# A GNN kernel: target table stored chunk by chunk in the first stage, two consecutive rows to a partition, and windows of 48 and 24 nodes

## What was changed

The windows are 48 nodes (W) and 24 nodes (W1, in columns that stay 32 apart). In the first stage the edge lists are loaded in two transfers, of 80 and of 3 partitions; the group ranges no longer go through DRAM but are spread over the partitions by a product with ones, and `relative()` runs at chunk 11 and not at the end. The table of target logits holds 12 bf16 values a node (the 4 logits in three parts) and not 24; it is made in front0, four chunks at a time, and stored there, and the wait for its store at the start of edges0 is gone. What the second half of the old table held is worked out again for each group by VectorE: one operation is added to `exponents`. `chunk_view` gives a partition two consecutive rows (`(u p t)`) and not two rows that lie 125 apart (`(u t p)`), in all stages; back0 and back1 pick their columns of the accumulators with a stride of two for it, and ffn1's numbering of nodes is changed to match.

```diff
+W = 48
 NPAD = N + W
 NB = 2
 QB = FULL // NB
+QS = QB // 16 * 16
 H0, D0 = 4, 64
-SUB, W1, ST = 3, 32, 2
+SUB, W1, ST = 3, 24, 2
+WP = 32
 T1 = SUB * ST
 GE1 = P * T1
...
                 def edges(i, n, s_i):
-                    sp.dma_start(st[:, i, :, :], a[n][0:FULL * GE].rearrange("(b q e) -> q b e", q=QB, e=GE))\
-                      .then_inc(s_i, 16)
+                    rows = a[n][0:FULL * GE].rearrange("(b q e) -> q b e", q=QB, e=GE)
+                    sp.dma_start(st[0:QS, i, :, :], rows[0:QS]).then_inc(s_i, 16)
+                    sp.dma_start(st[QS:QB, i, :, :], rows[QS:QB]).then_inc(s_i, 16)
                     sp.dma_start(tailI[:, i, :], a[n][FULL * GE:E].rearrange("(p j) -> p j", j=GT)).then_inc(s_i, 16)
 
                 def store(u, s):
                     sp.wait_ge(s_xnT, u + 1)
                     sp.dma_start(env["xnT_d"][0][:, :, bass.ds(u * CH, CH)], xnT[:, s, :, :]).then_inc(s_sx[s], 16)
                     sp.wait_ge(s_hrow, 2 * u + 2)
-                    rows_dma(sp, tab_v[u], hrow[:, s, :, 0:TAB0], s_st[s])
...
+                def store_dst(n, u0, m):
+                    sp.wait_ge(s_dp, n)
+                    rows_dma(sp, dst_v[:, bass.ds(u0, m), :],
+                             parts[:, 0:2 * m, :, :].rearrange("p (u t) i c -> p u (t i c)", t=2), s_tb)
 
...
                         sp.wait_ge(s_xn, u - 3)
                     load(u, s)
+                    if lo >= 10 and s == 1:
+                        store_dst(u - 5, u - 9, 4)
+                    elif lo == 9:
+                        store_dst(4, 0, 4)
                     if lo == 3:
                         edges(0, "dst", s_dst)
                         sp.dma_start(tailM[:, :], a["dst"][FULL * GE:E].rearrange("(o e) -> o e", o=1)).then_inc(s_dst, 16)
...
                     if lo >= 5:
                         store(u - 5, (s - 5) % 4)
                 chunks_unrolled(sp, step)
+                sp.wait_ge(s_zp, 1)
+                sp.dma_start(env["dst_tab"][N:NPAD, :], zpad[:, :]).then_inc(s_zp, 16)
+                store_dst(20, 16, 4)
                 for u in range(CHUNKS - 5, CHUNKS):
                     store(u, u % 4)
...
                         nc.vector.tensor_reduce(gm[:, :, i], stf[:, 0, :, :], AX.X, op)
                         nc.vector.tensor_reduce(gmt[:, i:i + 1], tailF[:, :], AX.X, op)
-                    v.drain().then_inc(s_mm, 1)
+                    v.drain()
+                    for i in range(2):
+                        for b in range(NB):
+                            last = nc.vector.tensor_scalar(gdiag[:, i, b, :], ident[0:QB, 0:QB], gm[:, b, i:i + 1], None, ALU.mult)
+                    last.then_inc(s_mm, 1)
 
                 def sources():
...
                     v.drain().then_inc(s_px, 1)
 
                 def relative():
-                    v.wait_ge(s_row, 32)
-                    nc.vector.tensor_copy(baseI[:, 0:GROUPS], grow[:, 0, :])
-                    nc.vector.tensor_tensor(out=sp_[:, :], in0=grow[:, 1, :], in1=grow[:, 0, :], op=ALU.subtract)
+                    v.wait_ge(s_row, 1)
+                    nc.vector.tensor_copy(grow[:, :], pR[0:1, 0:GROUPS])
+                    nc.vector.tensor_copy(baseI[:, 0:GROUPS], pR[0:1, 0:GROUPS])
...
+                def split(t0, n, stored):
+                    if stored is not None:
+                        v.wait_ge(s_tb, stored)
+                    left = adst_all[:, bass.ds(t0, n), H0:2 * H0]
+                    for i in range(3):
+                        nc.vector.tensor_copy(parts[:, 0:n, i, :], left)
+                        v.drain()
+                        if i < 2:
+                            nc.vector.tensor_tensor(out=rest[:, i, 0:n, :], in0=left, in1=parts[:, 0:n, i, :], op=ALU.subtract)
+                            v.drain()
+                            left = rest[:, i, 0:n, :]
+                    v.drain().then_inc(s_dp, 4)
 
                 def step(u, s, lo, hi):
...
-                    act.wait_ge(s_mm, 1)
-                    for i in range(2):
-                        act.dma_start(gd[i, 0:FULL].rearrange("(b q o) -> q b o", q=QB, o=1), gm[:, :, i:i + 1])\
-                           .then_inc(s_gd, 16)
-                        act.dma_start(gd[i:i + 1, FULL:GROUPS], gmt[:, i:i + 1]).then_inc(s_gd, 16)
-
-                def ranges_back():
-                    act.wait_ge(s_gd, 64)
-                    act.dma_start(grow[:, :, :], gd.rearrange("(o i) g -> o i g", o=1)).then_inc(s_row, 16)
-                    act.dma_start(gB[:, :], gd[0:1, :].broadcast_to([P, GROUPS])).then_inc(s_row, 16)
 
                 def normalize(u, s, lo):
...
 
+                def ranges():
+                    pe.wait_ge(s_mm, 1)
+                    for i in range(2):
+                        to = pR[:, GROUPS * i:GROUPS * i + GROUPS]
+                        nc.tensor.matmul(to[:, 0:FULL], ones[0:QB, :], gdiag[:, i, :, :].rearrange("q b n -> q (b n)"),
+                                         start=True, stop=True)
+                        last = nc.tensor.matmul(to[:, FULL:GROUPS], ones[0:1, :], gmt[:, i:i + 1], start=True, stop=True)
+                    last.then_inc(s_row, 1)
...
-                        sp.wait_ge(s_dt, 1)
-                        rows_dma(sp, adst[0:N, :].rearrange("(t p) c -> p t c", p=R),
-                                 dpart[:, :, :, :].rearrange("p t i c -> p t (i c)"), s_ad)
-                        sp.wait_ge(s_ad, 48)
 
                     def turned_ahead():
                         for b in range(2):
...
 
                     def step(g, s, lo, hi, k):
-                        if lo == 0:
...
+                        nc.vector.tensor_copy(amr[:, :], pE[0:1, 128:128 + H0]).then_inc(s_amrc, 1)
                         v.wait_ge(s_amb, 1)
...
-                        v.drain()
-                        nc.vector.scalar_tensor_tensor(out=dtab[:, :, 4:8], in0=g_[:, :, :], scalar=0.2, in1=g_[:, :, :],
-                                                       op0=ALU.mult, op1=ALU.max)
-                        v.drain()
-                        rest = dtab[:, :, :]
-                        for i in range(3):
-                            nc.vector.tensor_copy(dpart[:, :, i, :], rest)
-                            v.drain()
-                            if i < 2:
-                                nc.vector.tensor_tensor(out=drest[0:R, i, :, :], in0=rest,
-                                                        in1=dpart[:, :, i, :], op=ALU.subtract)
-                                v.drain()
-                                rest = drest[0:R, i, :, :]
-                        v.drain().then_inc(s_dt, 1)
 
                     def selves():
                         nc.vector.tensor_tensor(out=g_[:, :, :], in0=adst_all[:, :, 0:4], in1=adst_all[:, :, 4:8],
                                                 op=ALU.add)
+                        nc.vector.tensor_tensor(out=dtab[:, :, :], in0=adst_all[:, :, 4:8],
+                                                in1=amb[0:R, :].unsqueeze(1).broadcast_to([R, TILES, H0]), op=ALU.add)
                         v.drain()
                         nc.vector.scalar_tensor_tensor(out=pself[:, :, :], in0=g_[:, :, :], scalar=0.2, in1=g_[:, :, :],
                                                        op0=ALU.mult, op1=ALU.max)
+                        nc.vector.scalar_tensor_tensor(out=dtab[:, :, :], in0=dtab[:, :, :], scalar=0.2, in1=dtab[:, :, :],
+                                                       op0=ALU.mult, op1=ALU.max)
...
                         v.wait_ge(s_E, g + 1)
                         nc.vector.tensor_reduce(
-                            lg[:, :, :], pE[:, 0:24 * GT].rearrange("p (j i c) -> p j c i", i=3, c=8), AX.X,
+                            lg[:, :, :], pE[:, 0:3 * H0 * GT].rearrange("p (j i c) -> p j c i", i=3, c=H0), AX.X,
                             ALU.add).then_inc(s_lg, 1)
                         v.drain()
-                        nc.vector.tensor_tensor(out=ee[:, 0, :, :], in0=rows[:, s, :, C:C + H0], in1=lg[:, :, 0:H0],
-                                                op=ALU.add)
+                        nc.vector.tensor_tensor(out=ee[:, 0, :, :], in0=rows[:, s, :, C:C + H0], in1=lg[:, :, :], op=ALU.add)
+                        nc.vector.tensor_tensor(out=ee[:, 1, :, :], in0=lg[:, :, :],
+                                                in1=amb[:, :].unsqueeze(1).broadcast_to([P, GT, H0]), op=ALU.add)
                         v.drain()
-                        nc.vector.scalar_tensor_tensor(out=ee[:, 1, :, :], in0=ee[:, 0, :, :], scalar=0.2,
-                                                       in1=ee[:, 0, :, :], op0=ALU.mult, op1=ALU.max)
+                        nc.vector.scalar_tensor_tensor(out=ee[:, 2:4, :, :], in0=ee[:, 0:2, :, :], scalar=0.2,
+                                                       in1=ee[:, 0:2, :, :], op0=ALU.mult, op1=ALU.max)
                         v.drain()
```

(108 more changed lines are left out.)

62 lines of the change are left out of this document (29 added, 33 removed).

## What the kernel has to compute

```python
src = concatenate([_s, _d, _loop]); dst = concatenate([_d, _s, _loop]); both ordered by dst
xn = layernorm(x)
# layer 0, graph attention
h = (xn @ W).reshape(N, 4, 64)
e = leaky_relu(a_src[src] + a_dst[dst], 0.2)
alpha = softmax of e over the edges of each target
gnn0 = segment_sum(h[src] * alpha, dst) + bias
x = x + gnn0 + mix0(xn);  x = x + ffn0(layernorm(x))
# layer 1, messages with edge weights
w = silu(edge_attr_8 @ fc_w1) @ fc_w2
agg = segment_sum(products of w, edge_attr_4, y[src], dst)
x = x + gnn1(agg) + mix1(layernorm(x));  x = x + ffn1(layernorm(x))   # ffn1 keeps the top half of the nodes
```

## Where the time went without the edit

| | us |
|---|---|
| median of 3 runs | 4487.38 |
| lowest, highest | 4485.12, 4509.43 |
| the profiled execution's own time | 4493.23 |
| its span | 4491.3 |

### Its profile

How to read it: one execution, slowest core, us unless ns; L and a number is a source line. 1 busy time by engine, 2 the same in 40 slices (tenths; PEclk the granted TensorE clock), 3 DMA queues, 4 the chain that set the end, 5 groups by cost and what they waited for, 6 DMA issues and landing times. The chain is left out here.

```text
span 4491.3 us, 78007 instructions
## 1 busy us (share of the span) xinstructions
PE 3450.3 (77%) x22861; PEld 2540.8 (57%) x22861; DVE 2240.9 (50%) x5981; ACT 1432.0 (32%) x4610; POOL 1826.7 (41%) x1959
## 2 busy tenths in 40 slices
PE   5577777777777778799867777778777777778679
PEld 4455565556565666688734444444444444446668
DVE  3455455545454557566634444444444444455732
ACT  4222222222222226333223333333333333323612
POOL 2455555555555521011154444444444444442134
PEclk8687778877777789899967787777777787788889
DMA  5533223323233347423232222222222222233611
GB/s 141 131 81 81 78 77 81 83 79 81 78 80 82 83 106 200 112 83 89 70 93 66 64 69 64 66 66 65 64 68 65 64 68 65 62 84 90 182 38 49
DMA packets 367789, 375.55 MB, mean 84 GB/s; under 512 B 182578, under 2 KB 308873, under 8 KB 367448
## 3 DMA queue, kind: packets, MB, share of 16 engines
q0 software_dynamic: 89712, 230.26, 18.5%
q1 hardware_dynamic: 275684, 140.39, 12.7%
q10 hardware_dynamic: 2180, 2.71, 0.2%
HBM read 310.24 MB, written 63.00 MB: 83 GB/s over the span
## 5 line engine op out<-in xcount | busy, mean ns | idle before, releaser
L1997 POOL DMA_INDIRECT e_rows<-tab,e_ix x804 | 761.6, 947 | 1023.7 <-ACT e_ix L2042 819.5
L567 POOL DMA_INDIRECT e_rows<-tab,e_ix x805 | 762.6, 947 | 690.0 <-ACT e_ix L681 467.9
L2247 PE MATMUL e_pU<-e_msg,e_oh 128*32 128x128 f32 (+1 forms) x6672 | 476.8, 333 | 206.4 <-issue 200.5
L2177 DVE TENSOR_TENSOR e_msg<-e_pW,e_rows 128x256 f32<-128x256 f32 x417 | 176.0, 422 | 915.6 <-PE e_pW L2233 611.2
L981 PE MATMUL e_pU<-e_ohp,e_rows 128*128 128x128 f32 x3340 | 539.8, 322 | 102.8 <-issue 97.6
L981 PEld LDWEIGHTS e_pU<-e_ohp,e_rows 128*128 128x128 f32 x3340 | 506.5, 235 | 130.0 <-issue 124.5
L2247 PEld LDWEIGHTS e_pU<-e_msg,e_oh 128*32 128x32 f32 x6672 | 297.5, 121 | 348.9 <-issue 288.9
L2233 PE MATMUL e_pW<-e_w,e_hT 64*128 64x256 f32 x1668 | 435.1, 521 | 73.4 <-issue 40.7
L687 ACT CAST e_ohT<-e_pT 64x640 bf16<-64x640 f32 x167 | 114.6, 686 | 976.5 <-PE e_pT L962 517.4
L2179 DVE TENSOR_TENSOR e_msg<-e_pW,e_rows 128x384 f32<-128x384 f32 x834 | 422.0, 548 | 0.0
L962 PE MATMUL e_pT<-ident,e_oh 128*64 128x128 f32 x835 | 157.3, 316 | 215.4 <-issue 138.3
(11 more groups left out here) (455 smaller groups left out, 6066.1 us busy)
## 6 DMA issues: line engine op xcount, KB each, us to landing
e_rows<-tab,e_ix POOLq DMA_INDIRECT x1609
xnT<-f_xnT SPq DMA_DIRECT2D x25, 250.0 KB, 3.9
e_xk<-xnT SPq DMA_DIRECT2D x25, 250.0 KB
xnT<-b_xT SPq DMA_DIRECT2D x25, 250.0 KB, 3.0
m_xnT<-xnT SPq DMA_DIRECT2D x25, 250.0 KB
xnT<-m_xT SPq DMA_DIRECT2D x25, 250.0 KB, 2.7
ffn_norm<-xnT SPq DMA_DIRECT2D x25, 250.0 KB
tab<-f_hrow SPq DMA_DIRECT2D x25, 227.5 KB
```

Source lines behind the costliest of these rows:

```text
L567: nc.gpsimd.indirect_dma_start(out=rows[:, s, j, :], out_offset=None, in_=env["tab0"], in_offset=bass.IndirectOffsetOnAxis(ap=at[:, j:j + ...
L1997: nc.gpsimd.indirect_dma_start(out=rows[:, r % PER, j, :], out_offset=None, in_=env["tab1"], in_offset=bass.IndirectOffsetOnAxis(ap=at[:, ...
L2177: nc.vector.tensor_tensor(out=m[:, :, 0:8:7, :], in0=wa[:, :, :, 0, :], in1=x0, op=ALU.mult)
L2247: last = nc.tensor.matmul(u8[:, 0:8:2, :] if c == 0 else u8[:, 1:2 + 2 * c:2 * c, :], oh[:, r % 2, ST * i + j, c, :], m[:, 0:4, :] if c == ...
```

## Forecast, written ahead of the run

The steady edges0 loop was taken as a chain through TensorE and VectorE, not one full engine. Savings of 28 + 25 + 33 + 12 = 98 us off 4487 us gave 4389 us, range 4325 to 4440 us.

## Timing with the edit

About level: a run takes 0.33% more time than it did.

| | before | with the change |
|---|---|---|
| median of 42 runs, us | 4496.31 | 4512.72 |
| lowest to highest, us | 4473.84 to 4516.36 | 4488.77 to 4537.63 |
| span of the profiled execution, us | 4491.3 | 4504.0 |

The ratio is 1.0033, with a 95% interval of 1.0022 to 1.0045. The forecast was 4389 us, 98 us off the 4487 us of the first three runs.

What follows compares the result with a forecast made beforehand.

Steps and rivals of the forecast that it cites:

- three quarters of the columns can win only about 10 ns each, 0.2 us a group: Sums of edges0: 162 ns a matmul against unchanged weight loads of 152 ns, so narrowing wins only 0.2 us a group.
- the 33 us forecast for the steady loop: Steady part of edges0: narrower sums and weighted one-hots, less the added operation, taken as 0.2 us a group, 33 us.
- The reading of the steady stretch: Steady part of edges0: 1366.60 us over 167 groups, about 8.2 us each, TensorE busy 6.1 us and VectorE 4.1 us.
- a second pass: edges0: a group spanning more than 48 nodes forces another pass, about 5755 us; given little chance, slower overall 0.03.
- The start of the first edge stage: 25 us forecast: Start of edges0: TensorE's 20.75 us wait for target rows goes; 25 us off, slow first window loads included.
- The first stage: 28 us forecast: front0: queue waits of 13.65 us (source list) and 10.03 us (stored ranges), plus the target list, go; 28 us off.
- VectorE's net gain of 0.2 us a group: Steady edges0: weighted one-hots at 1472 ns lose 0.37 us; the added operation takes about 0.18 us back.
- The second edge stage: 12 us forecast: edges1: message streams stay as wide, only one-hots and additions on VectorE shrink; 12 us off.
- Two rows to a partition and the strided copies: Other stages: wider packets give some 5 us, and the strided copies cost as much.

## Looking back

### Why the prediction was wrong

**The main cause.** Narrowing the columns that TensorE streams in the sums of the first edge stage from 64 to 48 a head lowered its granted clock and made that loop slower. A group went from 8.91 to 9.19 us, and the share of time at 1.2 GHz instead of 2.4 GHz from 41% to 54%. Over the 144 groups between the 13th and the 157th this took 40.7 us, more than the earlier start had brought, 26.5 us at the 13th. Two opposite experiments show it. When VectorE kept the 48-wide tiles but TensorE streamed 64 columns, 16 of them zero, the changed kernel took 0.9912 of before and not 1.0033, with 8.85 us a group and 38% at the lower clock. When everything was 64 wide the changed kernel took 4459.0 us; with only the streams (and the additions of their results) cut to 48 it took 4522.5 us beside it, 1.0075 of before, with 9.18 us a group and 51%. So the narrow streams alone cost some 54 to 64 us.

**The step that failed: "three quarters of the columns can win only about 10 ns each, 0.2 us a group".** This and VectorE's smaller tiles made up the 33 us forecast for the steady loop, which instead grew by 0.28 us a group. The prediction took TensorE's time per column as given and asked only what fewer columns save. They save next to nothing: at the full clock 20 sums took 2.37 us with 96 columns and 2.40 us with 128, while the 20 weight loads between them took 2.31 us in both. The 162 and 152 ns that the prediction compared are means over both levels of the clock. And the narrow streams cost, through the clock. That it is the clock is seen in products that the change didn't touch, the 512-column ones for keys and values. At the full clock they took 618 ns on the mean in both kernels, and at the lower level 1092 and 1098 ns, but between 300 and 1500 us 51 of 176 were wholly at the lower level before and 124 of 172 after. So their mean went from 769 to 980 ns; it was 971 ns when only the streams of a kernel with wide windows were narrowed, and 778 ns when the narrow windows were streamed 64 wide. TensorE's busy time per group rose from 6.65 to 7.19 us with fewer columns and as many instructions. The mean granted clock of 0.79 stood in the row of the stage before the prediction was made, and was not read as something that the change could move. The clock gate is described in the Trainium skill, "TensorE: Matmul & The Clock Gate", section "Part 1: The HAM clock gate": the lower level is the default, and activity lifts the engine out of it. The traces agree as to the direction, with 41% of the time at the lower level with the wider streams and 54% with the narrower ones. The page's examples are of idle gaps; here the instructions and the weight loads were the same, and narrower streams were enough.

**The reading of the steady stretch.** The prediction divided 1366.60 us by all 167 groups and got 8.2 us a group, with TensorE busy for 6.1 us and VectorE for 4.1 us. But the stretch ended at 1530 us, and the last group's logits came at 1638.6 us. Its 764 gathers, five to a group, are 153 groups: 8.9 us each, with 6.6 and 4.5 us. The 33 us don't hang on this; the price of a second pass does, which would be nearer 1490 us (163.4 us to the last sums at 1653.9 us) than 1367 us.

**The start of the first edge stage: 25 us forecast, about 4 us gained.** The wait for the table of target logits did go: the first logits came 6.4 us after the stage's first TensorE instruction and not 27.2 us after. But the gathers of source rows had run on under that wait: before the first logits 21 of them had started in the kernel before, more than four groups' worth, and 5 in the changed one. Their start moved by only 22.5 us, which is the first stage's gain, and from the first group's lead of 43.4 us only 26.5 us were left at the thirteenth. A wait of 20.75 us that another engine uses to run ahead is not 20.75 us of time.

**The first stage: 28 us forecast, about 22 us gained.** This was right in kind; no run took its parts one by one. Issues that had stood for 9.77 and 13.65 us behind lists over 83 partitions took 0.25 us once the lists went in 80 and 3 partitions, the ranges' issue of 10.03 us is gone, and the longest issue left in the stage took 2.27 us. While a list over 83 partitions moved alone, the share of the 16 DMA engines was 0.07, at 26 GB/s, which is about one engine of 16; while the list over 80 and some node rows moved, it was 0.86, at 228 GB/s. The Trainium skill, "DMA: Bandwidth & Descriptors", section "Why a DMA increments its semaphore by 16 and not by 1", says that a transfer uses the largest number of engines up to 16 that divides the slowest dimension of both its sides. That is 1 for 83, which is prime, and 16 for 80, and the shares agree with it.

**VectorE's net gain of 0.2 us a group (0.37 less 0.18, some 32 us in all): smaller, and not clear of the spread.** VectorE's busy time fell from 4.47 to 3.97 us a group. What that won is small against the spread. With TensorE streaming 64 columns in both, the changed kernel took 4452.5 us with VectorE's tiles 48 wide and 4459.0 us with them 64 wide, and the intervals of the two ratios overlap (0.9882 to 0.9941 and 0.9886 to 0.9951). With TensorE streaming 48 columns in both, the ratios are 1.0033 and 1.0075, some 19 us apart, and their intervals just touch. So the medians give 6 and 19 us, or about 16 and 28 us if the 9 us are counted back that the windows of 24 seem to cost in the second edge stage (below), where the kernels of each pair differ too. That is less than the narrow streams cost in either case.

**The second edge stage: 12 us forecast, about 9 us lost.** Its TensorE streams messages, whose width didn't change. From the first to the last of these products it took 1837.6 us before and 1846.6 us after. Over six traces the three kernels with windows of 24 took 1843.9 to 1846.9 us and the three with 32 took 1833.6 to 1840.0 us, so the narrow window seems to cost some 9 us. That is most of what the profiled execution was longer by (12.7 us; it was 5.0 us behind at the last sum of the first edge stage, and 13.9 us behind at the last sum of the second). No run took that stage alone, and the cause stays open.

**The rest.** Two rows to a partition and the strided copies made no difference to be seen between the edge stages (602.7 us before, 603.4 us after, from the end of the last sums of the first to the first weights of the second). With the windows put back to 64 and 32 the change took 0.9919 of before; the windows alone, in the kernel before, took 1.0111. Their product, 1.0029, is the measured 1.0033 within its interval. The forecast of a second pass over the edges as the way to be slower didn't come true: there was one pass of 167 groups.

**What stays open.** That the streams act through the clock rests on the untouched products and on the two-sided experiments. What it is in the wider streams that the clock answers to is not settled. Extra products put elsewhere in the loop, 832 columns in 150 of the groups, lowered the share of the lower clock only from 54% to 49%. They brought the mean of the untouched products down to 813 ns, and the kernel still took 1.0083 of before, so where the work stands may matter as much as how much there is.

### What to carry to other kernels

Before narrowing a matmul's stream, look whether the weight loads between the matmuls already take as long. If they do, as here with 2.31 of 2.40 us, fewer columns save next to nothing, and where the stage's granted clock is below 1 they may cost. A run with the narrow tile kept for VectorE and a padded one streamed by TensorE tells; here it took 0.9912 of before, the lowest of all, though not clear of the kernel with everything wide (0.9919). Test parts that are joined in one change apart: here 0.9919 and 1.0111 hid each other. And value a wait by what the other engines do under it: if the one that feeds the loop runs ahead meanwhile, most of the wait may come back, as here, where about 4 of 20.75 us were gained. Last, count the groups that a stretch holds before dividing by them.

### What was not expected of the hardware

Adding 800 columns a group (20 instructions by 32 and 10 by 16) that compute nothing made the kernel faster by 1.2% (0.9912 against 1.0033), with the mean clock of the stage going from 0.73 to 0.81. The mean of matmul instructions of 512 columns moved by 27% (769 to 980 ns) through a change in other instructions of the same loop.
